# The projection of a two-layer graph attention kernel in four passes instead of two, with adjacency in three buffers

## The chip, the cores and the metric

One Trainium2 chip, 8 cores. Each core runs the same program on its own 512 of 4096 nodes (its rows of the attention), with all 4096 nodes as keys; nothing is exchanged between cores. The metric is the device time of the slowest core in microseconds, median of several executions.

## The reference

N = 4096 nodes, D = 512 features, H = 8 heads of F = 64. Layer 0 is a graph attention, layer 1 an ordinary attention under the same adjacency mask, with given keys `x2` and values `v`:

```python
hp = jnp.einsum('nd,hdf->hnf', h, W)
f_src = jnp.einsum('hnf,hf->hn', hp, a_src)
f_dst = jnp.einsum('hnf,hf->hn', hp, a_dst)
e = jax.nn.leaky_relu(f_src[:, :, None] + f_dst[:, None, :], 0.2)
att = softmax(where(adj > 0, e, -9e15))
x = layernorm(x + elu(einsum('hij,hjf->hif', att, hp)))
scores = where(adj > 0, einsum('hnd,hmd->hnm', q, k) / 8, -9e15)
x = layernorm(x + softmax(scores) @ v)
```

All in float32; adjacency is an int32 matrix of 4096 x 4096 (8 MB per core's part).

## The kernel before, in words

The layout is by tiles of 128 nodes, NT = 32 of them. Every product that has to be exact to float32 is made of float16 parts: x and W are split into a high and a low part, and three products are added (`HALVES`, L573).

**x stage.** Eight batches of x (1 MB, 4 tiles each) come in through SP's queue into four buffers (`load_x`, L414). ACT writes the high part (`x_high`, L747), DVE the low one (`x_low`, L946). PE multiplies with the weights (`project`, L573) in two halves of four heads; a block is 2 tiles, 24 matmuls. In the first half 16 columns more give f_src and f_dst, so a matmul has 272 columns, in the second 256. ACT copies a block to SBUF (`projected`, L758 and L762). The first half has its 16 blocks, one after the other, ahead of all gathering; PSUM holds two blocks, so block n waits for the copy of block n - 2.

**Masks.** Adjacency comes in 8 loads of 1 MB (`load_adj`, L421) into two buffers: X1, which is still free, and the end of mask_space. DVE turns each into float8 (`make_edges`, L961), 4 tiles (one unit) at a time. For a head and a unit, ACT computes the steps of f_src + f_dst > 0 with a Relu (`step`, L779, four instructions), DVE takes the bitwise and with the adjacency (`mask_pos`, L986) and the exclusive or for the other sign (`mask_neg`, L993). Some units have their step on DVE instead (`step_on_dve`, L979, four instructions): the fourth of each head, and in heads 1 to 6 the eighth too. Before the gathering five units' masks are made in advance (`EARLY`), and six steps of ACT stand between the copies of the first half (`STEP_AFTER`).

**Weighted values.** exp() of the leaky ReLU is a product of a factor of the source and a factor of the destination, one pair for each sign. For 8 tiles at a time (2 units) DVE multiplies hp with the factors (`weighted`, L1005), ACT writes the high part (`weighted_high`, L791), DVE the low one (`weighted_low`, L1012). The factors `ee` need the largest f_dst of all nodes: a chain DVE, PE, DVE, PE, DVE, ACT (L1177 to L1190, L880), which can start when the first half is copied.

**Gathering.** 64 units (8 heads of 8). For a unit PE runs `gather(n)` (L591), 64 matmuls with the masks as weights, 65 columns each: it waits for `uw_lo` and for both masks. Five units' masks can be held (`MASKS`): DVE's `mask_pos(n)` waits for `gat_done` of unit n - 5. The blocks of the second half stand between the units: four (`FILL`) ahead of unit 0, the other 12 after every two or three units (`PROJECT_AT`, the last after unit 27); ACT copies each five units later (`EVAC_LAG`). The order on each engine is written out by hand: on DVE a loop over 32 pairs of units (`for j in range(UCH)`), with pieces of the heads' ends in `head_slot`; on ACT and PE a loop over the 64 units. An engine works its list in order: an instruction that waits holds up all behind it.

**To the second layer.** k of the first pair of heads and then v are loaded (`load_kv`, 2 MB each) into hp_space after `weighted` 16, when the first half of hp is done with. ACT and DVE split k from unit 44 on (`K_FIRST`, `key_high`, L804, `key_low`, L1059); SP then stacks it by 8 copies within SBUF (`stack_keys`, L458) and fetches the largest key norm by way of DRAM (`spread_key_max`, L462, L465), which DVE reduces (`largest_key`, L1068) before it turns to the last head (`scale_low`, L1019). Then come the normalisation, the queries and the attention stage with 128 groups, neither of which the change touches.

## Time and profile before

| | us |
|---|---|
| runs: median (3 runs) | 575.67 |
| runs: lowest | 575.57 |
| the profiled execution | 574.76 |
| its span (slowest core, first to last instruction) | 572.9 |
| PE busy | 494.9 (86%) |
| DVE busy | 492.5 (86%) |
| ACT busy | 403.3 (70%) |

The profile is of one execution, on the slowest core (core 0). PE is TensorE's matmuls, DVE VectorE, ACT ScalarE, SP the engine whose queue issues the transfers. The cores' spans lie between 561.4 and 572.9 us at a mean granted clock of 0.945 to 0.962. An instruction's duration in the profile includes its fill; back to back, instructions on DVE and ACT start about 0.1 us earlier than the durations add up to. Matmuls overlap, so their spacing is read from starts.

### The profile page before, as it was taken

To read this page: it belongs to the slowest core of one execution; us is meant where nothing else is said; L and a number is where in the kernel's file an instruction comes from. 1 tells how busy PE (TensorE), PEld (TensorE's weight loads), DVE (VectorE), ACT (ScalarE), POOL (GpSimd) and SP (SyncE) were. 2 spreads that over 40 slices of the span, in tenths; PEclk is the share of its full clock that TensorE was granted. 3 is DMA by queue.
4 is the path that set the end of the run, shared out by engine and by line. 5 is a ranking of instruction groups with operands and counts; after the bars stand their busy time and mean duration, and the time that the engine had idled before them with its cause. 6 is when DMAs were issued, how large, how long until landed. Compare 5 with 4: busy or idle time off the path is not lost.

```text
span 572.9 us, 19293 instructions; the slowest of 8 cores (561.4 to 572.9 us)
## 1 busy us (share of the span) xinstructions
PE 494.9 (86%) x7938; PEld 379.9 (66%) x7938; DVE 492.5 (86%) x603; ACT 403.3 (70%) x509; POOL 48.7 (9%) x46
## 2 busy tenths in 40 slices
PE   1889989999997797778628999999999999999991
PEld 1668869999997796777624665656555665656551
DVE  2564679799999999999378999879996999899996
ACT  2584855989788599878335977689856977666650
POOL 2000000000000000000011005110410105120200
PEclk9879999999999799888858999999999999999997
DMA  7989740000004700006600563801583060000001
GB/s 206 302 259 299 217 153 16 10 15 10 22 3 114 203 23 13 11 2 151 157 1 1 135 140 88 239 3 32 118 206 101 1 139 21 2 1 2 2 2 73
DMA packets 33269, 50.01 MB, mean 87 GB/s; under 512 B 1944, under 2 KB 19864, under 8 KB 32672
## 3 DMA queue, kind: packets, MB, share of 16 engines
q1 hardware_dynamic: 33184, 48.79, 31.1%
q8 instruction: 64, 1.05, 0.8%
q14 instruction: 21, 0.17, 0.1%
HBM read 39.33 MB, written 1.07 MB: 71 GB/s over the span
## 4 chain that ended last, share of the span: by engine, by line
PE 59%; DVE 13%; issue 9%; DMA 9%; ACT 6%; SPq 1%; POOL 1%; DVEq 0%; POOLq 0%; ACTq 0%
PE bank L591 16%; PE bank L643 10%; PE bank L661 9%; PE bank L573 7%; PE bank L636 6%; DMA X<-in_adjT 5%; PE bank L647 5%; PE bank L665 4%; DMA mask_space<-in_xT 4%; DVE mask_space L1132 3%; ACT mask_space L779 2%; DVE mask_space L979 2%; ACT mask_space L847 2%; DVE mask_space L1125 1%; DVE mask_space L993 1%
## 5 line engine op out<-in xcount | busy, mean ns | idle before, releaser
L847 ACT ACTIVATE mask_space<-bank,shift 128x1024 f32<-128x1024 f32 x128 | 142.4, 1118 | 59.4 <-PE bank L647 40.9
L591 PE MATMUL bank<-mask_space 128*128 128x65 f16 x4096 | 144.8, 199 | 27.9 <-issue 12.6
L1132 DVE TENSOR_TENSOR mask_space<-mask_space 128x1024 f16<-128x1024 f32 x128 | 153.1, 1231 | 14.8 <-ACT mask_space L847 7.8
L591 PEld LDWEIGHTS bank<-mask_space 128*128 128x128 fp8e4 x4096 | 141.4, 101 | 31.1 <-issue 30.6
L779 ACT ACTIVATE mask_space<-src_space,dst_up 128x512 fp8e4<-128x512 f32 x200 | 126.5, 708 | 3.9 <-DVE dst_neg L957 3.9
L661 PE MATMUL bank<-x_hi_space,mask_space 128*128 128x129 f16 x1024 | 106.0, 220 | 4.8 <-DVE mask_space L1132 4.1
L661 PEld LDWEIGHTS bank<-x_hi_space,mask_space 128*128 128x128 bf16 x1024 | 91.6, 97 | 27.5 <-issue 16.0
L665 PE MATMUL bank<-x_hi_space,mask_space 128*128 128x65 f16 x1024 | 102.6, 192 | 0.0
L665 PEld LDWEIGHTS bank<-x_hi_space,mask_space 128*128 128x128 f16 x1024 | 90.3, 98 | 11.6
L573 PE MATMUL bank<-w_space,x_hi_space 128*128 128x272 f16 (+1 forms) x512 | 91.6, 284 | 5.1 <-DVE w_space L1153 2.8
L573 PE MATMUL bank<-w_space,x_lo_space 128*128 128x272 f16 (+1 forms) x256 | 72.7, 284 | 0.0
L647 PE MATMUL bank<-mask_space,maskI 128*128 128x512 fp8e4 x178 | 68.2, 383 | 0.0
L573 PEld LDWEIGHTS bank<-w_space,x_hi_space 128*128 128x128 f16 x512 | 50.4, 101 | 14.2 <-issue 5.6
L791 ACT ACTIVATE mask_space<-mask_space 128x1040 f16<-128x1040 f32 x32 | 34.9, 1089 | 29.9 <-PE bank L591 17.0
L1125 DVE SCALAR_TENSOR_TENSOR mask_space<-mask_space,adjT 128x1024 f32<-128x1024 f32 x39 | 49.8, 1278 | 3.6 <-ACT mask_space L847 3.6
L643 PE MATMUL bank<-w_space,x_lo_space 128*128 128x512 f16 x128 | 47.4, 391 | 0.0
L643 PE MATMUL bank<-w_space,mask_space 128*128 128x512 f16 x128 | 45.4, 384 | 0.0
L993 DVE TENSOR_TENSOR mask_space<-adjT,mask_space 128x512 int32<-128x512 int32 x64 | 44.1, 689 | 0.4
L1012 DVE TENSOR_TENSOR mask_space<-mask_space 128x1040 f16<-128x1040 f32 x32 | 39.6, 1238 | 0.1
L979 DVE SCALAR_TENSOR_TENSOR mask_space<-src_space,dst_neg,adjT 128x512 fp8e4<-128x512 f32 x56 | 38.3, 750 | 0.0
L986 DVE TENSOR_TENSOR mask_space<-mask_space,adjT 128x512 int32<-128x512 int32 x50 | 34.3, 686 | 4.2 <-ACT mask_space L779 4.2
L398 POOL TENSOR_TENSOR gat<-sum_space 128x256 f32<-128x256 f32 x7 | 17.7, 2522 | 153.2 <-ACT sum_space L853 153.2
(120 smaller groups left out, 484.9 us busy)
## 6 DMA issues: line engine op xcount, KB each, us to landing
mask_space<-in_xT SPq DMA_DIRECT2D x8, 1024.0 KB, 12.4
hp_space<-in_x2T SPq DMA_DIRECT2D x4, 2048.0 KB, 13.7
hp_space<-in_v SPq DMA_DIRECT2D x4, 2048.0 KB, 18.6
X<-in_adjT SPq DMA_DIRECT2D x4, 1024.0 KB, 7.5
mask_space<-in_adjT SPq DMA_DIRECT2D x4, 1024.0 KB, 7.6
x_lo_space<-x_lo_space SPq DMA_DIRECT2D x16, 256.0 KB
mask_space<-x_lo_space SPq DMA_DIRECT2D x16, 256.0 KB
src_space<-src_scratch SPq DMA_DIRECT2D x8, 256.0 KB, 3.3
```

The costliest lines, as they stand in the source:

```text
L573: last = nc.tensor.matmul(psH[half][n % 2][:, k, :], x_part[xk][:, 2 * i + k, c, :], Wh[:, wk, c, half, 0:width], start=(c == 0 and wk == ...
L591: last = nc.tensor.matmul(psU[h % 2][:, k, r * F1 : (r + 1) * F1], mask[k][:, n % MASKS, t * IB + r * P : t * IB + (r + 1) * P], uw[:, n / ...
L643: last = nc.tensor.matmul(dst, keys[:, jt * P : (jt + 1) * P], qT[:, h % 2, 1 - k, :], start=False, stop=not mask_on_pe(G))
L647: last = nc.tensor.matmul(dst, maskI[:], no_edges(g)[:, k, :], start=False, stop=True)
L661: nc.tensor.matmul(psO[:, r // 2, to : to + F1 + F], Ehi[:, G % RING, rows], vals[:, 0 : F1 + F], start=(g == 0 and k == 0 and r % 2 == 0) ...
L665: last = nc.tensor.matmul(psO[:, r // 2, to : to + F1], plo[:, G % RING, rows], vals[:, 0:F1], start=False, stop=(g == GROUPS - 1), skip_g ...
L779: last = act.activation(steps[:, n % STEPS, t * IB : (t + 1) * IB], src_bc[:, h % 2, :], ACT.Relu, bias=dst_up[:, jt, h : h + 1], scale=ST ...
L847: act.activation(E[:, G % RING, :], psS[G % 2], ACT.Exp, bias=shift[:, h : h + 1], scale=SCALE).then_inc(e_ready, 1)
L979: last = nc.vector.scalar_tensor_tensor(mpos[:, n % MASKS, t * IB : (t + 1) * IB], src_bc[:, h % 2, :], dst_neg[:, jt, h : h + 1], adjT[:, ...
L993: nc.vector.tensor_tensor(words(mneg[:, n % MASKS, :]), unit_edges(n % UNITS), words(mpos[:, n % MASKS, :]), ALU.bitwise_xor).then_inc(mne ...
L1125: nc.vector.scalar_tensor_tensor(e, e, 1.0 / EDGE, edges(g), ALU.mult, ALU.mult).then_inc(em_done, 1)
L1132: nc.vector.tensor_tensor(plo[:, G % RING, :], E[:, G % RING, :], Ehi[:, G % RING, :], ALU.subtract).then_inc(plo_done, 1)
```

## The change

The projection goes in four passes (quarters) of two heads. A block is now 4 tiles with 48 matmuls: of 144 columns in the first pass, of 128 in the others. Only the first pass, 8 blocks, and four blocks of the next stand ahead of the gathering; the other 20 stand between units 0 and 42, and ACT copies each two units later. hp has two buffers of two heads, used in turn; k is loaded after `weighted` 24, v after `weighted` 32. Adjacency is staged in X1 and two buffers of a space of its own, and only its first two units are made ahead of DVE's loop, the other six in it. One unit's masks are made ahead, and two of ACT's steps. Lines of three dots are left out.

```diff
-    HA = H // 2
-    HW = HA * F1
+    QUARTERS = 4
+    HA = H // QUARTERS
...
+    DX = D + 2 * H
...
-    HPAIRS = NT // 2
+    PB = 4
+    BLOCKS = NT // PB
...
-        hp = (view(hp_space, 0, F32, NT, HA, F1), view(x_hi_space, 0, F32, NT, HA, F1))
...
+        hp = view(hp_space, 0, F32, 2, NT, HA, F1)
+
+        Wh = view(w_space, 0, F16, 2, C, DX)
...
-            view(mask_space, MASK_BYTES - UT * IB * 4, I32, UT, IB),
+            view(adj_space, 0, I32, UT, IB),
+            view(adj_space, UT * IB * 4, I32, UT, IB),
         )
+        ADJS = len(adj_s)
...
-        psH = [
-            [bank[:, 2 * i : 2 * i + 2, 0:HX] for i in range(2)],
-            [bank[:, b, 0 : 2 * HF].rearrange("p (t d) -> p t d", t=2) for b in (6, 7)],
-        ]
+        psF = [bank[:, 2 * i : 2 * i + 2, 0 : 2 * HX].rearrange("p b (t d) -> p b t d", t=2) for i in range(2)]
+        psH = [bank[:, b, :].rearrange("p (t d) -> p t d", t=PB) for b in (6, 7)]
...
+        def columns(quarter):
+
+            return slice(0, HX) if quarter == 0 else slice(quarter * HF + 2 * H, (quarter + 1) * HF + 2 * H)
+
         FILL = 4
-        PROJECT_AT = {5 * i // 2: FILL + i for i in range(HPAIRS - FILL)}
-
-        EVAC_LAG = 5
-        EARLY = 5
-
-        STEP_AFTER = {8: 0, 9: 1, 10: 2, 12: 4, 13: 5, 15: 6}
-        PARTS = ((0, NT // 2), (NT // 2, 3 * NT // 4), (3 * NT // 4, NT))
+        LATER = (QUARTERS - 1) * BLOCKS
+        PROJECT_AT = {9 * i // 4: FILL + i for i in range(LATER - FILL)}
+
+        EVAC_LAG = 2
+        STEPS_FIRST = 2
+        PARTS = ((0, NT // 2), (NT // 2, NT))
...
-                    if m < 2:
+                    if m == 0:
                         sp.wait_ge(wa_ps, 1)
-                    need(sp, adj_made, m - 1)
-                    sp.dma_start(adj_s[m % 2], adj_v[:, m * UT : (m + 1) * UT, :]).then_inc(adj_in[m % 2], 16)
+                    need(sp, adj_made, m + 1 - ADJS)
+                    sp.dma_start(adj_s[m % ADJS], adj_v[:, m * UT : (m + 1) * UT, :]).then_inc(adj_in[m % ADJS], 16)
...
-                def load_kv(c):
+                def load_k(c):
                     if c == 0:
-                        sp.wait_ge(tw_made, UCH // 2)
+                        sp.wait_ge(tw_made, 3 * UCH // 4)
                     else:
                         sp.wait_ge(k_hi, c * PIECES)
                         sp.wait_ge(k_lo, c * PIECES)
                         sp.wait_ge(k_sq, c * PIECES)
                     sp.dma_start(k_s, x2_v[c]).then_inc(k_in, 16)
-                    need(sp, v_hi, c * PIECES)
-                    need(sp, v_lo, c * PIECES)
+
+                def load_v(c):
+                    if c == 0:
+
+                        sp.wait_ge(tw_made, UCH)
+                    else:
+                        sp.wait_ge(v_hi, c * PIECES)
+                        sp.wait_ge(v_lo, c * PIECES)
...
-                for m in range(2):
-                    load_adj(m)
                 sp.wait_ge(src_out, 16)
                 load_src(0)
                 load_src(1)
-                for m in range(2, UNITS):
+                for m in range(UNITS):
                     load_adj(m)
                 sp.wait_ge(adj_made, UNITS)
                 sp.dma_start(X1[:], own_v).then_inc(own_in, 16)
                 for h in range(2, 6):
                     load_src(h)
-                load_kv(0)
+                load_k(0)
                 load_src(6)
                 load_src(7)
+                load_v(0)
                 stack_keys(0)
                 spread_key_max(0)
                 for c in range(1, PAIRS):
-                    load_kv(c)
+                    load_k(c)
+                    load_v(c)
...
-                def project(half, i):
-
-                    n = half * HPAIRS + i
-                    width = HF if half else HX
-                    if half == 0:
-                        pe.wait_ge(x_lo, 2 * i // SUB + 1)
-                    if i == 0:
-
-                        pe.wait_ge(w_lo, half + 2)
+                def project(quarter, i):
+
+                    n = quarter * BLOCKS + i
+                    if quarter == 0:
+                        pe.wait_ge(x_lo, i + 1)
+                    if n in (0, BLOCKS):
+
+                        pe.wait_ge(w_lo, quarter + 2)
                     need(pe, hp_sb, n - 1)
-                    for k in range(2):
+                    for k in range(PB):
                         for c in range(C):
                             for wk, xk in HALVES:
                                 last = nc.tensor.matmul(
-                                    psH[half][n % 2][:, k, :], x_part[xk][:, 2 * i + k, c, :], Wh[:, wk, c, half, 0:width],
+                                    psF[n % 2][:, k // 2, k % 2, :] if quarter == 0 else psH[n % 2][:, k, :],
+                                    x_part[xk][:, PB * i + k, c, :], Wh[:, wk, c, columns(quarter)],
                                     start=(c == 0 and wk == xk), stop=(c == C - 1 and xk == 1),
                                 )
                     last.then_inc(hp_ps, 1)
+
+                def project_later(i):
+                    project(1 + i // BLOCKS, i % BLOCKS)
...
-                for i in range(HPAIRS):
+                for i in range(BLOCKS):
                     project(0, i)
-                    if i == SUB - 1:
-
-                        pe.wait_ge(hp_sb, SUB // 2)
+                    if i == 1:
+
+                        pe.wait_ge(hp_sb, 1)
                         for r in range(SUB):
                             last = nc.tensor.transpose(psX[0:H, r * P : (r + 1) * P], fall[:, r, 0, :], ident[:])
                         last.then_inc(f_turned, 1)
-                project(1, 0)
+                project_later(0)
                 pe.wait_ge(f_chain, 1)
                 nc.tensor.transpose(psT[0:H, 0:P], f_top[:], ident[:]).then_inc(f_turned, 1)
-                project(1, 1)
                 pe.wait_ge(f_chain, 3)
                 nc.tensor.transpose(psT[:, P : P + H], row_bc[:], ident[0:H, 0:H]).then_inc(f_turned, 1)
-                for i in range(2, FILL):
-                    project(1, i)
+                for i in range(1, FILL):
+                    project_later(i)
                 for n in range(MU):
                     gather(n)
                     i = PROJECT_AT.get(n)
                     if i is not None:
-                        project(1, i)
+                        project_later(i)
...
-                def projected(half, i):
-
-                    n = half * HPAIRS + i
+                def projected(quarter, i):
+
+                    n = quarter * BLOCKS + i
                     act.wait_ge(hp_ps, n + 1)
                     if n == 0:
                         act.wait_ge(consts, 5)
-                    last = act.activation(
-                        hp[half][:, 2 * i : 2 * i + 2, :, 0:F], psH[half][n % 2][:, :, 0:HF].rearrange("p t (h f) -> p t h f", f=F), ACT.Copy
-                    )
-                    if half == 0:
+                    if quarter > 1 and i == 0:
+
+                        act.wait_ge(tw_made, (quarter - 1) * HA * CHUNKS)
+                    to = hp[:, quarter % 2, PB * i : PB * i + PB, :, 0:F]
+                    if quarter:
+                        last = act.activation(to, psH[n % 2].rearrange("p t (h f) -> p t h f", f=F), ACT.Copy)
+                    else:
+                        for b in range(2):
+                            act.activation(to[:, 2 * b : 2 * b + 2], psF[n % 2][:, b, :, 0:HF].rearrange("p t (h f) -> p t h f", f=F), ACT.Copy)
                         last = act.activation(
-                            fall[:, 2 * i : 2 * i + 2].rearrange("p t k h -> p t (k h)"), psH[0][n % 2][:, :, HF:HX], ACT.Copy, scale=1.0 / W_UP
+                            fall[:, PB * i : PB * i + PB].rearrange("p (b t) k h -> p b t (k h)", b=2), psF[n % 2][:, :, :, HF:HX],
+                            ACT.Copy, scale=1.0 / W_UP,
                         )
                     last.then_inc(hp_sb, 1)
+
+                def projected_later(i):
+                    projected(1 + i // BLOCKS, i % BLOCKS)
...
-                for i in range(XB - 2, HPAIRS):
-                    projected(0, i)
-                    if i in STEP_AFTER:
-                        step(STEP_AFTER[i])
-                projected(1, 0)
+                projected(0, BLOCKS - 2)
+                projected(0, BLOCKS - 1)
+                step(0)
+                step(1)
+                projected_later(0)
                 act.wait_ge(w_made, 2)
                 act.activation(ee[:, :, :, 0], dd, ACT.Exp, bias=lgs[:]).then_inc(ee_made, 1)
                 act.activation(ee[:, :, :, 1], dd, ACT.Exp, bias=lgs[:], scale=SLOPE).then_inc(ee_made, 1)
-                projected(1, 1)
                 act.wait_ge(share_made, 1)
                 act.activation(low_share[:], low_share[:], ACT.Exp).then_inc(share_made, 1)
                 weighted_high(0)
+                projected_later(1)
                 for n in range(MU):
                     if n % 2 == 0 and n // 2 + 1 < UCH:
                         weighted_high(n // 2 + 1)
-                    if n < 2:
-                        projected(1, 2 + n)
-                    if n not in STEP_AFTER.values() and not step_on_dve(n):
+                    if n < FILL - 2:
+                        projected_later(2 + n)
+                    if n >= STEPS_FIRST and not step_on_dve(n):
                         step(n)
                     i = PROJECT_AT.get(n - EVAC_LAG)
                     if i is not None:
-                        projected(1, i)
+                        projected_later(i)
...
-                    half = h // HA
-                    if w == 0:
-                        dve.wait_ge(hp_sb, HPAIRS)
-                    if h == HA:
-                        dve.wait_ge(hp_ones, q + 1)
+                    if h % HA == 0:
+                        dve.wait_ge(hp_sb, h // HA * BLOCKS + (q + 1) * CT // PB)
...
-                        tw[:, w % 2], hp[half][:, tiles, h % HA, :].unsqueeze(2).to_broadcast([P, CT, 2, F1]),
...
-                make_edges(0)
-                make_edges(1)
                 destinations(0)
-                make_edges(2)
-                for n in range(EARLY):
-                    mask_pos(n)
-                    if n == 1:
-                        destinations(1)
-                    if 3 + n < UNITS - 1:
-                        make_edges(3 + n)
-                    mask_neg(n)
-
-
-                dve.wait_ge(hp_sb, HPAIRS)
+                dve.wait_ge(hp_sb, BLOCKS)
                 nc.vector.tensor_reduce(f_top[:], fall[:, :, 1, :].rearrange("p t h -> p h t"), AX_X, ALU.max).then_inc(f_chain, 1)
-                destinations(2)
+                destinations(1)
                 dve.wait_ge(f_turned, 2)
                 nc.vector.tensor_reduce(row_top[:], psT[0:H, 0:P], AX_X, ALU.max).then_inc(f_chain, 1)
                 dve.wait_ge(f_chain, 2)
                 nc.vector.tensor_copy(row_bc[:], row_top[:].to_broadcast([H, P])).then_inc(f_chain, 1)
-                make_edges(UNITS - 1)
+                make_edges(0)
...
+                mask_pos(0)
+                mask_neg(0)
                 dve.wait_ge(ee_made, 2)
                 dve.wait_ge(src_out, 16)
                 weighted(0)
+                make_edges(1)
+                weighted_low(0)
                 weighted(1)
-                weighted_low(0)
...
-                    if n >= EARLY:
+                    if n:
                         mask_pos(n)
                     head_slot(4 * j)
                     if j + 1 < UCH:
                         weighted_low(j + 1)
-                    if n >= EARLY:
+                    if n:
                         mask_neg(n)
                     head_slot(4 * j + 1)
-                    if n + 1 >= EARLY:
-                        mask_pos(n + 1)
-                    if UCH // 2 <= j + 3 < UCH // 2 + CHUNKS:
-
-                        q = (j + 3) % CHUNKS
-                        dve.wait_ge(hp_sb, HPAIRS + (q + 1) * CT // 2)
-                        nc.vector.memset(hp[1][:, q * CT : (q + 1) * CT, :, F:F1], W_UP).then_inc(hp_ones, 1)
+                    mask_pos(n + 1)
+                    if n + 2 < UNITS:
+                        make_edges(n + 2)
                     if j + 3 < UCH:
                         weighted(j + 3)
                     head_slot(4 * j + 2)
-                    if n + 1 >= EARLY:
-                        mask_neg(n + 1)
+                    mask_neg(n + 1)
                     head_slot(4 * j + 3)
+                    if n + 3 < UNITS:
+                        make_edges(n + 3)
...
-    nc = bass.Bass("TRN2", target_bir_lowering=False)
+    nc = bass.Bass("TRN2", target_bir_lowering=False, dynamic_dma_scratch_size=1024)
```

## Rows read from the trace of the kernel before

**Rows 1.** Busy time by stretch: length, PE, PEld, DVE, ACT, POOL, PEclk, DMA share, GB/s.

```profile
140.00:182.00 42.00, 42.00 (x1052) 40.65 (x1049) 41.31 (x66) 35.08 (x55) 0.00 (x0) 1.00 0.07 16
...
240.00:258.00 18.00, 13.14 (x319) 12.64 (x316) 18.00 (x27) 13.45 (x20) 0.00 (x0) 0.83 0.01 2
```

**Rows 2.** Timeline of DVE, x stage: start, length, instruction, idle before.

```profile
31.44 2.29 DVE L946 TENSOR_TENSOR x_lo_space<-mask_space,x_hi_space 128x2048 f16<-128x2048 f32 x1 [2.81 <-ACT x_hi_space L747]
...
43.42 2.29 DVE L946 TENSOR_TENSOR x_lo_space<-mask_space,x_hi_space 128x2048 f16<-128x2048 f32 x1 [0.84 <-ACT x_hi_space L747]
```

**Rows 3.** x stage: two rows of PE's timeline, and one stretch (as rows 1).

```profile
27.86 0.40 PE L573 MATMUL bank<-w_space,x_hi_space 128*128 128x272 f16 x2
...
28.21 0.40 PE L573 MATMUL bank<-w_space,x_hi_space 128*128 128x272 f16 x2
...
38.00:40.00 2.00, 2.00 (x16) 1.55 (x15) 2.00 (x2) 1.60 (x1) 0.00 (x0) 0.81 1.17 294
```

**Rows 4.** Waits from 45.7 to 81 us: us in total, times, longest.

```profile
DVE adjT L961 <- DMA X<-in_adjT: 8.4, 4, 4.8
...
DVE tops L1185 <- PE bank L706: 1.1, 1, 1.1
```

**Rows 5.** Timeline of DVE, chain ahead of the loop: its first instruction, the loop's first.

```profile
75.80 0.57 DVE L1177 TENSOR_REDUCE f_top<-fall 128x8 f32<-128x256 f32 x1
...
86.68 1.24 DVE L1012 TENSOR_TENSOR mask_space<-mask_space 128x1040 f16<-128x1040 f32 x1
```

**Rows 6.** Timeline of PE: two units, the start of a block, three units.

```profile
90.29 4.16 PE L591 MATMUL bank<-mask_space 128*128 128x65 f16 x128
94.29 0.38 PE L573 MATMUL bank<-w_space,x_hi_space 128*128 128x256 f16 x2
...
96.91 6.16 PE L591 MATMUL bank<-mask_space 128*128 128x65 f16 x192
```

**Rows 7.** Timeline of PE, attention: first and last of 16 matmuls in turn.

```profile
340.87 0.22 PE L661 MATMUL bank<-x_hi_space,mask_space 128*128 128x129 f16 x1
...
341.54 0.19 PE L665 MATMUL bank<-x_hi_space,mask_space 128*128 128x65 f16 x1
```

**Rows 8.** Groups by shape, 20 to 290 us: count, busy us, mean ns, idle before.

```profile
L779 ACT ACTIVATE mask_space<-src_space,dst_up 128x512 fp8e4<-128x512 f32 x200 | 126.5, 708 | 3.9 <-DVE dst_neg L957 3.9
L573 PEld LDWEIGHTS bank<-w_space,x_hi_space 128*128 128x128 f16 x512 | 50.4, 101 | 14.2 <-issue 5.6
...
L791 ACT ACTIVATE mask_space<-mask_space 128x1040 f16<-128x1040 f32 x32 | 34.9, 1089 | 29.9 <-PE bank L591 17.0 <-DVE mask_space L1005 12.7
L986 DVE TENSOR_TENSOR mask_space<-mask_space,adjT 128x512 int32<-128x512 int32 x50 | 34.3, 686 | 4.2 <-ACT mask_space L779 4.2
...
L758 ACT ACTIVATE x_hi_space<-bank 128x512 f32<-128x512 f32 x16 | 9.2, 581 | 3.3 <-PE bank L573 3.2
L961 DVE TENSOR_SCALAR adjT<-X 128x2048 fp8e4<-128x2048 int32 x4 | 4.9, 1227 | 8.4 <-DMA X<-in_adjT 8.4
```

**Rows 9.** Timeline of DVE: mask_pos of units 8, 42 and 45.

```profile
102.80 0.69 DVE L986 TENSOR_TENSOR mask_space<-mask_space,adjT 128x512 int32<-128x512 int32 x1 [2.81 <-ACT mask_space L779]
...
209.31 0.69 DVE L986 TENSOR_TENSOR mask_space<-mask_space,adjT 128x512 int32<-128x512 int32 x1
...
219.20 0.66 DVE L986 TENSOR_TENSOR mask_space<-mask_space,adjT 128x512 int32<-128x512 int32 x1
```

**Rows 10.** End of the gathering: timelines of SP's queue (stack_keys) and of DVE.

```profile
258.36 8.11 SPq L458 DMA_DIRECT2D x_lo_space<-x_lo_space  x8
...
280.21 0.42 DVE L1068 TENSOR_REDUCE kx<-fall 128x2 f32<-128x256 f32 x1 [2.85 <-DMA fall<-kmax_scratch]
288.34 0.43 DVE L1019 TENSOR_TENSOR scaled<-bank,low_share 128x260 f32<-128x260 f32 x1 [7.71 <-PE bank L591]
```

**Rows 11.** While k and v come in: one stretch (as rows 1), and PE's timeline.

```profile
182.00:184.00 2.00, 0.61 (x20) 0.52 (x17) 2.00 (x3) 0.64 (x1) 0.00 (x0) 1.00 1.01 331
...
188.68 6.27 PE L591 MATMUL bank<-mask_space 128*128 128x65 f16 x125 [6.07 <-issue]
```

More of the change, by code:

```diff
@@ L272, in gat_then_attention @@
         wa_ps = sem("wa_ps")
-        adj_in = named("adj_in", 2)
+        adj_in = named("adj_in", ADJS)
         adj_made = sem("adj_made")
@@ L856, in outputs, with weights_high @@
                     ).then_inc(o_out, 1)
-                def weights_high(half):
-                    act.wait_ge(w_in[half], 16)
-                    act.activation(Wh[:, 0, :, half, 0:HF], Wsb[:, half], ACT.Copy, scale=W_UP).then_inc(w_hi, 1)
+                def weights_high(later):
+                    act.wait_ge(w_in[later], 16)
+                    if later:
+                        act.activation(Wh[:, 0, :, HX:DX], Wsb[:, :, HF:D], ACT.Copy, scale=W_UP).then_inc(w_hi, 1)
+                    else:
+                        act.activation(Wh[:, 0, :, 0:HF], Wsb[:, :, 0:HF], ACT.Copy, scale=W_UP).then_inc(w_hi, 1)
                 weights_high(0)
@@ L866, in _ @@
                 act.wait_ge(wa_ps, 1)
-                act.activation(Wh[:, 0, :, 0, HF:HX], psW, ACT.Copy, scale=1.0 / W_UP).then_inc(w_hi, 1)
+                act.activation(Wh[:, 0, :, HF:HX], psW, ACT.Copy, scale=1.0 / W_UP).then_inc(w_hi, 1)
                 for b in range(1, XB):
```

39 lines of the change are left out of this document (20 added, 19 removed).

## The prediction

> **What bounds the kernel now.** I read the busy time by stretch first [rows 1]. From 140 to 182 us, where projection blocks stand between the gathering units, PE and DVE are both full (42.00 and 41.31 of 42.00 us). In 240 to 258 DVE is full at 18.00 of 18.00 and PE is at 13.14. So the gathering stage has two limits: PE together with DVE while blocks are left, DVE after them. The end of DVE's loop is read in front of its next wait: the row at 280.21 was idle for 2.85 us, so the loop ended at 277.36 [rows 10]. What follows (the last normalisation and the attention stage) is not touched by the diff, so I price the change at this point and carry the difference to the end.
>
> Then I read the timelines of DVE and PE from the last x batch on. x_low of the last batch ends at 45.7 us [rows 2], but the first gathering unit starts only at about 86, since PE has the 16 blocks of the first half and four of the second ahead of it. In that time DVE has idle time, 8.4 us of it in four waits for adjacency [rows 4], and after it the chain for the row tops, from 75.80 to the start of the loop at 86.68 [rows 5].
>
> **The change part by part.** *Projection before the gathering.* A first-pass matmul now has 144 columns instead of 272. At the full clock three 272-column matmuls take 0.35 us (27.86 to 28.21), 117 ns each [rows 3]; less 128 columns at 2.4 GHz that is 63 ns, and a block of 48 matmuls 3.0 us. Batches 3 to 7 end between 33.7 and 45.7 us [rows 2], five of them some 3 us apart, so PE idles now and then for x. In this stretch the granted clock was 0.81 already with PE full [rows 3]; at 0.81 a block takes 3.7 us. Five blocks from 33.7 on end at 52.2 at that clock and, waiting for x where it is late, at 49.3 at the full one. I take the middle, 50.75, and 0.95 for the evacuation (two copies of half the width and the small one): 51.7.
>
> Then DVE's chain. Before, it needed 86.68 - 75.80 = 10.9 us from the maximum to the loop. New in it: mask_pos(0) and mask_neg(0) (0.6 each from start to start), make_edges(1) (1.15 so), and PE's first turn, which now stands behind a whole block whose copy it doesn't need (0.9 later). Gone: the wait of 1.1 us for the second turn [rows 4], as no block stands ahead of it any more. ACT makes step(0), step(1), a copy and ee in 6.4 us from 51.7, about when DVE has its masks: no cost. Sum 10.9 + 1.2 + 1.15 + 0.9 - 1.1 = 13.0. Loop start 64.7 instead of 86.68: 22.0 us earlier. gather(0) starts with uw_lo(1), 2.3 us ahead of it, at 62.4.
>
> *What DVE does in its loop.* Before: 277.36 - 86.68 = 190.7 us. Off: the four writes of ones with their waits, 1.0; its idle time for ACT's steps, 4.2 [rows 8]. On: the masks of units 1 to 4 (4 x 1.2, and 2.05 more since unit 3 is a DVE step), 6.85, and six make_edges (1.15 net of 1.23, [rows 8]), 6.9. Sum 199.2: on DVE's pace alone the loop ends at 263.9.
>
> *What PE does in its loop.* A unit of 64 matmuls takes 2.00 us (90.29 to 94.29 for two, [rows 6]). A block before was 24 matmuls of 256 columns, 2.62 us (94.29 to 96.91, [rows 6]); now it is 48 of 128 columns. The nearest rows are the attention's: 8 matmuls of 129 and 7 of 65 columns, each with an f16 or bf16 weight load of its own, between 340.87 and 341.54, 0.67 us; less 7 x 31.2 ns that is 56.5 ns each [rows 7]. I take 56 ns, 2.69 us per block; bounds 2.56 (128 columns at 2.4 GHz, worked out from the 256-column row without its overhead) and 4.85 (every load's 101 ns in the open, [rows 8]). The loop now has 20 blocks, not 12, until unit 42, not 27. From gather(0): 62.4 + 43 x 2.00 + 20 x 2.69 = 202.2. In units 0 to 7 PE waits for DVE, which has edges, masks and a DVE step there (16.1 us for units 2 to 5 against PE's 13.4; over the eight units I count 5.5 us of idle): 207.7. From unit 8 (DVE at 91.3, PE at 94.6) to unit 42 DVE needs what it needed before, 209.31 - 102.80 less the writes of ones and its small idles, about 104.5 [rows 9], so it would be at 195.8. PE comes to unit 42 at 203.0, 7 us later: PE is the bound there.
>
> The Trainium skill (TensorE: Matmul & The Clock Gate, Back-to-back issue gap) says that a stream of weight load and matmul sustains about 81 ns per matmul at 128 columns. By it a block would take 3.9 us and the forecast would be 24 us later; the 129-column rows [rows 7] speak against it.
>
> *The evacuation two units behind.* Before, ACT copied a block out five units after PE was told to make it; now two. ACT works in order: behind the waiting copy stand the weighted parts and the Relu steps, and DVE's masks wait for these. After the end of a block at unit m, unit m+3 needs 0.48 copy + 0.98 weighted_high (even units only) + 2.45 step + 0.1 + 0.6 mask = 4.6, with the starts about 5.0 us [rows 8]. Where the next block comes only at m+3, PE has two units, 4.0 us, to cover this: 1.0 us is lost at units 18 and 36, nothing at 9 (no weighted part) and 27 (DVE step). Where a block stands in between there is 6.7 us of cover. Cost 2.0 us; bounds 0 and 1.7 for each of 20 blocks.
>
> *k and v.* k (2 MB) is loaded after weighted(23), about unit 41, no longer after unit 24, and v after weighted(31). Before, while k and v came in at 331 GB/s, PE stood still from 182.6 to 188.68 with no releaser, then took 50 ns per matmul (125 in 6.27 us) instead of 31 [rows 11]: its next instructions came late while the transfers ran, as I read it. DVE was not stopped then. Now this falls into PE-bound time. Half the bytes; bounds 0 and 6.1 + 2.4 for the slow clock, I take 2.0. PE ends the last block at 211.7.
>
> *From there.* ACT waits for that copy at unit 44, then key_high (0.94) and step(45): copy, key, step and starts are 4.2 us, mask_pos(45) starts at 215.9. Before it started at 219.20 and the loop ended 58.2 us later [rows 9, 10]. Now 215.9 + 58.2 = 274.1, 3.3 us earlier.
>
> *The end of the stage.* Before, DVE sat from 280.6 to 288.34 waiting for PE [rows 10], which was slowed by the next k and v. Now v stands in the queue ahead of the stack of keys (8 copies, 8.1 us to issue) and the key maximum, and largest_key stands on DVE ahead of the last head. From the first stack copy to the maximum it took 21.9 us [rows 10]. v is issued 14.4 us before DVE's loop end; with 2 MB at the 331 GB/s that the DMA reached [rows 11] (6.3 us) the maximum is there 10 to 13.8 us after the loop end, against 11.0 for PE before. I take 0; bounds -1 and +3.
>
> *Adjacency in three buffers.* The first three loads have no wait among them; the waits [rows 4] go, but lie in time in which PE was the bound. In the loop a buffer comes free three units (over 9 us) before it is used again, which a load of 1 MB can meet at the rate above (3.2 us and its start). I cost this at nothing; the cover is thin, and a late load costs DVE its lateness.
>
> **Sum.** The profiled execution took 574.76 us (span 572.9): 574.76 - 3.3 = 571.5. The median of the runs shown is 575.67, 0.9 above it: 572.4 us. So most of the 22.0 us gained ahead of the loop comes back as work in it (13.8 us more on DVE, 21 us more blocks on PE).
>
> **The rivals.**
> A. *The loop runs at DVE's pace.* PE's idle time is smaller than I count, the copies find their blocks ready. For it: DVE idled just 4.2 us in a loop with a coupling of this kind. Against: 139.8 us of PE work until the last block, 203.0 against 195.8 at unit 42. Then the end is 13.5 earlier: 562.2 us.
> B. *The transfers bite.* The full stall of 6.1 and 2.4 us of slow clock at k (6.5 more than counted), key_high waits for k, and the key maximum 3 us late behind v: 572.4 + 9.5 = 582.
> C. *Slower: each copy at two units' lag stops the three engines.* ACT's order makes DVE's masks late after every block, since DVE is often 1.15 us into another instruction: 5.7 against 4.0 us, 1.7 lost at the 18 blocks not counted: +30, 602 us. It decides from 0.22 us per block. Against it: a block in between covers it in three intervals of four.
> D. *Narrow matmuls are bound by their weight loads.* At 101 ns each [rows 8] instead of 56: 20 x 48 x 45 ns = 43 us: 615. Against it: 129-column matmuls at 56.5 ns [rows 7], and 31 ns per matmul with its load [rows 6]. (The page named above would give a milder case of this.)
>
> **Chances.** Forecast 0.48 (its own range 566 to 579), A 0.25, B 0.15, C 0.09, D 0.03. This kernel's measurement can tell about 2%: under 564.2 lies most of A and a little of the forecast, 0.25; over 587.2 C and D, 0.12; the rest 0.63. The range takes in A and B: 560 to 584.
>
> **What would show it.** First gathering matmul at 61 to 64 us; x-stage clock below 1.0; 48-matmul blocks of 2.7 us; DVE waits on ACT's steps around units 8 to 45 with ACT waiting for the projection; the projection done at 208 to 215; DVE full from unit 45; a PE gap during k. Wrong if the loop ends before 266 (A), or if the projection's copies release most of ACT's idle time in each block (C).

## The result, and the profile after

The changed kernel is slower: 594.28 us (592.44 to 594.9), 1.0344 times the time before, with a 95% interval of 1.0314 to 1.0375 (the medians shown give 1.032). Some executions of every kernel, the one before too, have one die at a lower granted clock and take some per cent longer; the ratios leave these out. The forecast was 572.4 us in a range of 560 to 584, so the result lies outside it, on the other side. The profiled execution has a span of 592.3 us on its slowest core (core 4) against 572.9 before: 19.4 us more.

I read the front of the stage first, in the timelines of DVE and PE of the kernel after (start, length, instruction, idle before and its releaser):

```profile
52.17 0.59 DVE L1187 TENSOR_REDUCE f_top<-fall 128x8 f32<-128x256 f32 x1 [5.38 <-ACT fall L781]
...
65.33 1.24 DVE L1032 TENSOR_TENSOR mask_space<-mask_space 128x1040 f16<-128x1040 f32 x1
```

```profile
62.17 0.27 PE L584 MATMUL bank<-w_space,x_hi_space 128*128 128x128 f16 x2 [0.95 <-ACT hp_space L777]
...
64.84 2.16 PE L606 MATMUL bank<-mask_space 128*128 128x65 f16 x64
```

DVE's loop starts at 65.33, where it had started at 86.68 [rows 5]: the 21 us ahead of the loop are really gained. A block of 48 matmuls lies between 62.17 and 64.84: 2.67 us, 56 ns per matmul. What comes behind is told by the waits (us in total, times, longest us):

```profile
ACT hp_space L777 <- PE bank L584: 47.5, 18, 6.0
...
DVE mask_space L1009 <- ACT mask_space L802: 27.3, 16, 4.6
PE bank L606 <- DVE mask_space L1016: 12.1, 21, 0.9
...
PE bank L606 <- DVE mask_space L1002: 10.4, 9, 1.8
PE bank L606 <- DVE mask_space L1009: 4.9, 7, 1.1
```

Each of the three engines waits for the next one. ACT waits 47.5 us for the projection's blocks, to copy them. DVE waits 27.3 us for ACT's steps; before it was 4.2 us, and DVE waited for nothing else in its loop for long [rows 8]. PE waits 27.4 us for DVE's masks (12.1 + 10.4 + 4.9), where it was 14.8 before. It is so on every core: DVE's waits for steps are 23.1 to 28.4 us after the change, 3.8 to 4.5 before. The busy time by stretch shows the same; its columns are those of [rows 1]:

```profile
100.00:140.00 40.00, 35.81 (x883) 35.24 (x880) 34.30 (x50) 26.04 (x42) 0.00 (x0) 0.96 0.03 10
140.00:182.00 42.00, 38.25 (x1009) 37.77 (x1006) 36.26 (x54) 31.89 (x50) 0.00 (x0) 0.99 0.05 14
```

From 140 to 182 us PE is at 38.25 of 42.00 and DVE at 36.26, where they had 42.00 and 41.31. No engine is the bound any more, though none is idle for long: what bounds is the chain through all three. The longest of DVE's 16 waits, in the timelines of ACT, DVE and PE:

```profile
186.85 0.60 ACT L777 ACTIVATE hp_space<-bank 128x512 f32<-128x512 f32 x1 [3.50 <-PE bank L584]
187.35 1.08 ACT L811 ACTIVATE mask_space<-mask_space 128x1040 f16<-128x1040 f32 x1
188.33 2.54 ACT L802 ACTIVATE mask_space<-src_space,dst_up 128x512 fp8e4<-128x512 f32 x4
```

```profile
190.97 0.69 DVE L1009 TENSOR_TENSOR mask_space<-mask_space,adjT 128x512 int32<-128x512 int32 x1 [4.65 <-ACT mask_space L802]
191.58 1.23 DVE L1032 TENSOR_TENSOR mask_space<-mask_space 128x1040 f16<-128x1040 f32 x1
192.73 0.68 DVE L1016 TENSOR_TENSOR mask_space<-adjT,mask_space 128x512 int32<-128x512 int32 x1
193.33 2.73 DVE L1002 SCALAR_TENSOR_TENSOR mask_space<-src_space,dst_neg,adjT 128x512 fp8e4<-128x512 f32 x4
```

```profile
193.27 2.16 PE L606 MATMUL bank<-mask_space 128*128 128x65 f16 x64
196.21 1.16 PE L606 MATMUL bank<-mask_space 128*128 128x65 f16 x32 [0.78 <-DVE mask_space L1002]
197.96 0.22 PE L606 MATMUL bank<-mask_space 128*128 128x65 f16 x2 [0.59 <-DVE mask_space L1016]
```

ACT has stood at a copy for 3.50 us, until the block ends at 186.85. Weighted part and step behind it end at 190.87, and only then can DVE make its next mask; it has idled for 4.65 us. PE doesn't feel that at once: two units and another block keep it busy until 193.27. But DVE has lost 4.65 us of its lead, and at 196.21 and 197.96, at its next long piece (a step on DVE, 2.73 us), PE waits for it. The block itself was slow here: 3.4 us, as its first matmuls took 107 ns each, at the 1.2 GHz level of the clock, behind waits of PE of 1.17 and 0.60 us.

The end of the stage, in the timelines of DVE and SP:

```profile
291.89 0.42 DVE L1074 SCALAR_TENSOR_TENSOR X<-elu,X 128x256 f32<-128x256 f32 x1
307.72 0.42 DVE L1088 TENSOR_REDUCE kx<-fall 128x2 f32<-128x256 f32 x1 [15.41 <-DMA fall<-kmax_scratch]
308.06 0.42 DVE L1039 TENSOR_TENSOR scaled<-bank,low_share 128x260 f32<-128x260 f32 x1
```

```profile
277.38 0.38 SPq L451 DMA_DIRECT2D hp_space<-in_v  x1
277.92 16.23 SPq L469 DMA_DIRECT2D x_lo_space<-x_lo_space  x8
294.26 1.11 SPq L473 DMA_DIRECT2D kmax_scratch<-kmx  x1
301.34 0.32 SPq L476 DMA_DIRECT2D fall<-kmax_scratch  x1
```

The loop ends at 307.72 - 15.41 = 292.3, 14.9 us later than the 277.36 before. Then DVE waits 15.41 us for the key maximum and goes straight on to the last head at 308.06, 15.8 us behind the loop; before, 10.98 us passed from the end of the loop to the same place (277.36 to 288.34, [rows 10]), and what ended it was PE. That is 4.8 us more. The issue of the eight stack copies behind the load of v takes 16.23 us where it took 8.11. Loop and tail, 14.9 and 4.8, are the 19.4 us by which the span grew, to 0.3 us; nothing of size moved behind them.

The loop itself is 292.3 - 65.3 = 227.0 us long, of which 27.3 are the waits: 199.7 us of DVE's own work.

### The profile page after: what moved, and what is told of

Read it like the earlier page. It is cut to its first block, busy times and chain, and to the rows that moved or that the text cites. A ratio compares the mean times of both kernels' runs of the same rounds, so it can differ in the third digit from the quotient of the medians.

```text
span 592.3 us, 20822 instructions; the slowest of 8 cores (586.6 to 592.3 us)
## 1 busy us (share of the span) xinstructions
PE 499.2 (84%) x8706; PEld 397.6 (67%) x8706; DVE 491.6 (83%) x597; ACT 402.7 (68%) x509; POOL 48.9 (8%) x46
## 4 chain that ended last, share of the span: by engine, by line
PE 48%; DVE 17%; ACT 12%; issue 12%; DMA 6%; SPq 3%; DVEq 1%; POOL 1%; ACTq 0%; POOLq 0%
PE bank L584 10%; PE bank L658 8%; PE bank L676 8%; ACT mask_space L802 6%; PE bank L606 6%; PE bank L651 5%; PE bank L662 4%; PE bank L680 4%; DVE mask_space L1152 4%; DMA mask_space<-in_xT 4%; DVE mask_space L1002 3%; SPq L469 3%; ACT mask_space L811 2%; ACT mask_space L867 2%; DVE mask_space L1145 2%
## 5 line engine op out<-in xcount | busy, mean ns | idle before, releaser
L606 PE MATMUL bank<-mask_space 128*128 128x65 f16 x4096 | 147.0, 197 | 31.0 <-DVE mask_space L1016 12.1
L584 PE MATMUL bank<-w_space,x_hi_space 128*128 128x128 f16 (+1 forms) x1024 | 97.4, 228 | 7.3 <-DVE w_space L1174 3.0
L584 PE MATMUL bank<-w_space,x_lo_space 128*128 128x128 f16 (+1 forms) x512 | 95.4, 228 | 0.0
L584 PEld LDWEIGHTS bank<-w_space,x_hi_space 128*128 128x128 f16 x1024 | 83.1, 102 | 8.0 <-issue 8.0
L1009 DVE TENSOR_TENSOR mask_space<-mask_space,adjT 128x512 int32<-128x512 int32 x50 | 34.2, 683 | 27.4 <-ACT mask_space L802 27.3
L584 PEld LDWEIGHTS bank<-w_space,x_lo_space 128*128 128x128 f16 x512 | 52.2, 102 | 0.0
L777 ACT ACTIVATE hp_space<-bank 128x512 f32<-128x512 f32 x24 | 14.2, 595 | 47.6 <-PE bank L584 47.5
## 6 DMA issues: line engine op xcount, KB each, us to landing
hp_space<-in_x2T SPq DMA_DIRECT2D x4, 2048.0 KB, 12.1
hp_space<-in_v SPq DMA_DIRECT2D x4, 2048.0 KB, 16.5
```

The source lines that it names most:

```text
L584: last = nc.tensor.matmul(psF[n % 2][:, k // 2, k % 2, :] if quarter == 0 else psH[n % 2][:, k, :], x_part[xk][:, PB * i + k, c, :], Wh[:, ...
L606: last = nc.tensor.matmul(psU[h % 2][:, k, r * F1 : (r + 1) * F1], mask[k][:, n % MASKS, t * IB + r * P : t * IB + (r + 1) * P], uw[:, n / ...
```

## The experiments

Two theories stood for most of the loss. *Lag*: it comes from the copies two units behind. *Work*: it comes from the 20 blocks of 48 matmuls and the masks in the loop, whatever the lag. Beside them, the wait for the key maximum. Each experiment's ratio is to the kernel before, with a 95% interval. The expectations number the kernels: the first has the copies five units behind, the second the later key maximum, the fourth both, the fifth the closer blocks and the sixth the later keys, each of these two on top of the fourth.

**Copies five units behind, as before.** Since the last copy now falls behind the first key norms, which use the same bank of PSUM, PE's first key norms wait for all copies.

```diff
-        EVAC_LAG = 2
+        EVAC_LAG = 5
...
+                    if c == 0 and i == 0:
+                        pe.wait_ge(hp_sb, QUARTERS * BLOCKS)
```

> The changed kernel with its projection blocks copied out five units behind PE instead of two. Theory 1 (the early copy makes ACT wait for PE, ACT's steps come late, DVE's masks late, and PE waits for these: a ring of three engines): ACT's wait for the projection falls from 47 us to under 15, DVE's wait for steps in its loop from 27 us to under 8, the loop ends at about 274 instead of 292, time ratio to the kernel before 1.00 to 1.01 instead of 1.034. Theory 2 (PE has more work in this stretch, 20 blocks instead of 12, and DVE only mirrors PE): DVE's waits change their name but stay, the loop ends at 288 or later, ratio 1.025 or more.

Measured: 0.9991 (0.9952 to 1.003). The waits of this kernel, and the row behind the loop in DVE's timeline:

```profile
DVE kx L1090 <- DMA fall<-kmax_scratch: 14.8, 1, 14.8
...
DVE mask_space L1011 <- ACT mask_space L804: 11.7, 2, 9.6
```

```profile
288.81 0.42 DVE L1090 TENSOR_REDUCE kx<-fall 128x2 f32<-128x256 f32 x1 [14.80 <-DMA fall<-kmax_scratch]
```

DVE's 16 waits for a step are two, and the loop ends at 274.0, 18.3 us earlier than with the lag of two. The lag theory holds for most of the loss: the kernel is level with the one before. One of the two waits left is 9.6 us long, more than I expected for all of them; the wait for the key maximum is untouched at 14.8.

**The key maximum reduced later.** `largest_key(0)` is moved on DVE from ahead of the last head's `scale_low` to where its value is first used.

```diff
-                largest_key(0)
                 scale_low(LAST)
...
+                largest_key(0)
                 bound(0)
```

> The changed kernel with DVE's reduction of the largest key norm moved from in front of the last head to in front of its use. Theory (v ahead of the stack of keys in the queue makes the maximum late, and DVE's order makes the last head wait for it): DVE turns to the last head when PE ends, about 7 us after its loop instead of 15.7; 8 to 9 us faster than the changed kernel, ratio about 1.019. Rival (the stack of keys itself is late too, and scores wait for it): the wait moves to PE or DVE before the first scores, gain under 3 us.

Measured: 1.0255 (1.0187 to 1.0323). In DVE's timeline the last head now follows the loop, and waits for PE:

```profile
306.91 0.43 DVE L1039 TENSOR_TENSOR scaled<-bank,low_share 128x260 f32<-128x260 f32 x1 [13.02 <-PE bank L606]
```

The intervals of this kernel and of the changed one touch, so that anything came back isn't told by the times; the 8 to 9 us expected didn't show in them. On this core, the slowest, a second wait of nearly the same length stands behind the key maximum, for PE. PE is late itself: its issue stopped three times, for 2.27, 2.40 and 4.42 us, with no releaser. On the other seven cores DVE waits only 4.0 to 9.9 us for PE. The median core of an execution takes 578.7 to 585.3 us, where it was 587.9 to 590.1: most cores gain, by up to 10 us, and the slowest, which is the metric, hardly does.

**The lag of two in the kernel before.** The rival to the lag theory is that only the new blocks make the lag matter.

```diff
-        EVAC_LAG = 5
+        EVAC_LAG = 2
```

> The kernel before with its blocks copied out two units behind PE instead of five, nothing else. Theory 1: DVE's wait for ACT's steps in the loop rises from 4 us to 12 to 20 us, the kernel is 8 to 15 us slower, ratio 1.015 to 1.026. Theory 2 (the lag is harmless; the cost is in the added PE work): ratio within 0.995 to 1.005.

Measured: 1.0263 (1.0197 to 1.0329), with 12 blocks in the loop instead of 20. Its waits:

```profile
ACT x_hi_space L758 <- PE bank L573: 33.2, 12, 5.0
...
DVE mask_space L986 <- ACT mask_space L779: 18.0, 9, 6.2
```

The price per block is 18.0 - 4.2 = 13.8 us over 12 blocks, 1.2 us. After the change the waits are 27.3 over 20, 1.4 us, and what the lag alone adds (23.2, measured below) is 1.2 us. So the lag costs the kernel before as much for each block; the four passes only have more blocks to pay for.

**Both repairs.** The edits of the first two experiments together.

> Both edits of the first two kernels of this call together. If both theories hold and add: 26 us faster than the changed kernel, ratio 0.985 to 0.995. If the ring of engines is only replaced by PE as the bound, 1.00 to 1.015.

Measured: 0.9877 (0.9803 to 0.9951). From 100 to 182 us PE and DVE are both full again. Beside the lag alone (0.9991) the later key maximum is now worth 1.1%, with intervals that just don't touch: where DVE waited 14.80 us for it, it waits 6.95 for PE. What is left, in ACT's timeline, DVE's behind it, and DVE's behind the loop:

```profile
211.65 1.06 ACT L826 ACTIVATE x_lo_space<-hp_space 128x1024 f16<-128x1024 f32 x1 [9.20 <-PE bank L584]
```

```profile
215.26 0.69 DVE L1011 TENSOR_TENSOR mask_space<-mask_space,adjT 128x512 int32<-128x512 int32 x1 [9.35 <-ACT mask_space L804]
...
282.60 0.43 DVE L1041 TENSOR_TENSOR scaled<-bank,low_share 128x260 f32<-128x260 f32 x1 [6.95 <-PE bank L606]
```

`key_high` writes where the low part of x lies, which the projection's last block still reads. It stands on ACT at unit 44; PE runs some units behind ACT and is only at that block. The step behind it waits as well, and DVE loses 9.35 us. Two ways to remove that follow: end the blocks earlier, or split the keys later.

**The blocks closer together**, one after every second unit, the last after unit 38 instead of 42.

```diff
-        PROJECT_AT = {9 * i // 4: FILL + i for i in range(LATER - FILL)}
+        PROJECT_AT = {2 * i: FILL + i for i in range(LATER - FILL)}
```

> Lag 5 and the late key maximum (the fourth kernel), with a projection block after every second unit, so that the last stands after unit 38 instead of 42. There ACT's key_high at unit 44 waited 9.2 us for the last block and DVE 9.3 us for the step behind it. Theory (the wait is only for the last block's place in PE's order): both waits fall below 2 us, 6 to 9 us faster than the fourth kernel, ratio 0.972 to 0.98. Rival (PE is full up to there, so what is done sooner makes the units late): the wait moves to DVE's masks or to PE, gain under 2 us, ratio 0.985 or more.

Measured: 0.9798 (0.9761 to 0.9835). The long wait is gone, but DVE now waits eight times for steps, 7.9 us in all. The interval overlaps that of the kernel it started from.

**The keys split three units later.** The second way, on the kernel with both repairs.

```diff
-        K_FIRST = {44 + 3 * i: i for i in range(PIECES)}
+        K_FIRST = {47 + 3 * i: i for i in range(PIECES)}
```

> The fourth kernel with the four pieces of the first keys split three units later (47 to 56 instead of 44 to 53). The same wait is given three more units, 6 us of PE: DVE's wait of 9.3 us falls to 3 us or less, 5 to 9 us faster than the fourth kernel, ratio 0.973 to 0.98. Rival: the stack of keys starts 9 us later and is then what the first scores wait for; gain under 2 us.

Measured: 0.968 (0.9635 to 0.9725), 558.74 us, better than expected and the lowest ratio of the study. Its waits in the loop, its busy time by stretch, and the row behind the loop:

```profile
DVE mask_space L1011 <- ACT mask_space L804: 2.3, 2, 1.4
...
ACT hp_space L779 <- PE bank L584: 3.1, 4, 1.1
```

```profile
140.00:182.00 42.00, 42.00 (x1125) 42.00 (x1121) 42.00 (x63) 35.15 (x54) 0.00 (x0) 1.00 0.09 16
```

```profile
273.12 0.43 DVE L1041 TENSOR_TENSOR scaled<-bank,low_share 128x260 f32<-128x260 f32 x1 [7.83 <-PE bank L606]
```

The loop ends at 273.12 - 7.83 = 265.3, 12.1 us earlier than before the change; it is, within about 1 us, at DVE's own work plus 2.3 us of waiting. Both ways together were tried as well:

> The sixth kernel with a block after every second unit. Both edits remove the same wait of key_high for the last block, so they don't add: ratio 0.964 to 0.974. If denser blocks stop DVE for themselves (7.9 us of short waits in the fifth kernel): 0.975 to 0.985.

It gave 0.976 (0.9701 to 0.9819), with 7.2 us in nine waits of DVE: the closer blocks give nothing once the keys are later, and bring short waits of their own. That they cost anything in time isn't told by the intervals, which overlap.

**The lag alone, from the best kernel.** In the kernels with lag five so far other things had changed too, so the disputed term is measured from here, with lags of three and of two in place of five (the wait ahead of the first key norms falls away with them).

> The sixth kernel with a lag of three units instead of five. The kernel with lag three of the call before had DVE waits of 11.6 us, 4.9 of them at the key split, which are gone here. Theory (PE's three units cover ACT's chain): 2 to 6 us slower than the sixth kernel, ratio 0.971 to 0.98.

> The sixth kernel with the lag of the change, two units. If the ring of engines is the cause by itself: DVE waits 20 to 27 us for ACT's steps, its loop ends 18 to 24 us later than the sixth kernel's, ratio 1.00 to 1.012. If lag and key split only hurt together: below 0.985.

| units behind | ratio | DVE waits for steps, us (times) | ACT waits for the projection, us |
|---|---|---|---|
| 5 | 0.968 (0.9635 to 0.9725) | 2.3 (2) | 3.1 |
| 3 | 0.9786 (0.9728 to 0.9843) | 6.7 (6) | 27.7 |
| 2 | 1.0117 (1.0082 to 1.0152) | 25.5 (15) | 47.4 |

This is the cleanest reading of the term. From five to two, DVE waits 23.2 us longer, its loop ends 24.5 us later (289.8 against 265.3), and the span grows from 557.6 to 578.8, 21.2 us; the ratios differ by 0.044, 25 us. Every core shows it: 0.6 to 4.3 us of waits at a lag of five, 20.7 to 26.2 at two. ACT may wait much with little harm (27.7 us at a lag of three cost DVE only 4.4 us more, and about 6 us of time by the ratios): the step from three to two is what hurts.

**A lag of three in the changed kernel**, with the key maximum later, had been tried before that.

> The changed kernel with the late key maximum and a lag of three units instead of two (two gave 1.0255, five 0.988). By the chain copy, weighted part, step, mask of 5.0 to 5.7 us against PE's cover of three units, 6.0 us at least: nearly all of the gain of lag five, ratio 0.985 to 0.998. If the cover must hold ACT's whole work of the units between as well, a good part of the loss stays: 1.003 to 1.018.

Its four runs lay between 568.79 and 581.56 us, too far apart for a ratio, so neither expectation is told by the time. In its profile DVE waits 11.6 us in eight parts for steps: no more than the 11.4 in two parts at a lag of five, but only 4.9 of them at the key split, where it was 9.3.

**v behind the key maximum.** From the kernel with the lag of five, `load_v(0)` moved behind `spread_key_max(0)` in SP's queue.

```diff
                 load_src(6)
                 load_src(7)
-                load_v(0)
                 stack_keys(0)
                 spread_key_max(0)
+                load_v(0)
```

> Lag 5 with the key maximum at its old place (the first kernel), and v loaded behind the stack of keys and the key maximum instead of ahead of them. Theory (v ahead in the queue makes the maximum late): the 8 stack copies are issued in 8 to 9 us instead of 15.5, DVE's wait for the maximum falls from 14.8 us to 0 to 5, and DVE waits for PE instead; ACT waits for v in exchange. Rival (the maximum is late for its own round trip through DRAM): its wait stays above 10 us.

It ran twice, 573.09 and 593.50 us, which gives no ratio. Timelines of SP, DVE and ACT of the first, and before them SP's row of the kernel it started from:

```profile
259.61 15.45 SPq L469 DMA_DIRECT2D x_lo_space<-x_lo_space  x8
```

```profile
255.13 8.13 SPq L469 DMA_DIRECT2D x_lo_space<-x_lo_space  x8
```

```profile
279.65 0.42 DVE L1090 TENSOR_REDUCE kx<-fall 128x2 f32<-128x256 f32 x1 [5.48 <-DMA fall<-kmax_scratch]
```

```profile
287.43 3.90 ACT L843 ACTIVATE x_hi_space<-hp_space 128x1024 f16<-128x1024 f32 x4 [16.76 <-DMA hp_space<-in_v]
```

With v behind it, the stack starts 4.5 us earlier, as SP no longer waits for `weighted` 32 ahead of it, its issue takes 8.13 us again instead of 15.45, and DVE's wait falls from 14.80 to 5.48. But v is now late for ACT, by 16.76 us, and the span of 571.4 us is only 2.0 under that of the kernel it started from. So v ahead of the stack makes the maximum late, by its start and by its issue; to reduce the maximum later costs less than to move v. With the keys three units later the slow issue goes too: there 8.2 us lie between v and the stack, and the stack takes 7.94 us although v is ahead of it.

**Adjacency in two buffers.** From the best kernel, the third buffer taken away.

```diff
             view(adj_space, 0, I32, UT, IB),
-            view(adj_space, UT * IB * 4, I32, UT, IB),
```

> The sixth kernel (lag 5, late key maximum, keys three units later: ratio 0.968) with adjacency in two buffers instead of three. A buffer then comes free two units before its next use, 5.5 to 6 us, where a load of 1 MB landed in 5.5 to 6.7 us. Theory (the third buffer covers the landing): DVE waits for adjacency by 1 to 2 us in each of the five or six loads in its loop, 3 to 8 us slower than the sixth kernel, ratio 0.974 to 0.982. Rival (two are enough, the loads hide in the units): ratio 0.965 to 0.971.

Measured: 0.9738 (0.9684 to 0.9792). This overlaps the 0.968 (0.9635 to 0.9725) with three, so the times don't settle it. DVE waits for adjacency only at 54.95 and 84.01 us, 0.80 and 0.95 us, and the spans are 558.1 and 557.6. The waits expected at each of five or six loads are not there; by the trace the third buffer is worth 1 or 2 us at most.

## Why the prediction was wrong

*What held.* The x stage: quarter 0 copied at 52.1 (51.7 said). DVE's loop start: 65.33 (64.7). The block: 2.67 us (2.69); the Trainium skill (TensorE: Matmul & The Clock Gate, Back-to-back issue gap) gives about 81 ns for a matmul of 128 columns with its weight load, and the trace doesn't agree: 56 ns. That refutes D as well, which took 101. First gathering matmul: 64.84 (61 to 64 said, 62.4 in the sum), a little late, since DVE was ready but PE still had a block to finish. DVE's work in the loop: 199.7 us (199.2). Adjacency: DVE never waited for it. Behind the stage nothing of size moved.

*The step that failed: "The evacuation two units behind".* It was priced at 2.0 us, with 1.0 us lost at two units. Measured from lag five to two in the same kernel it is 23.2 us of waiting for DVE and 21.2 us of span. In the changed kernel nearly all of the delay is there by unit 45, whose first mask was forecast for 215.9 and came 16.5 us later:

```profile
232.41 0.69 DVE L1009 TENSOR_TENSOR mask_space<-mask_space,adjT 128x512 int32<-128x512 int32 x1 [3.97 <-ACT mask_space L802]
```

The last block ended at about 228, not at 211.7, and the loop at 292.3, not at 274.1. These last 18.2 us and the 4.8 at the end of the stage are the miss of the profiled execution (593.94 against 571.5), to 0.6 us.

The chain behind the block was read rightly: 4.6 us were said from the end of a block to the next mask, and the turn shown above takes 4.8 (186.85 to the mask's end at about 191.66). What was wrong is whose time it costs. I compared the chain with what PE has to do in the meantime (4.0 us, or 6.7 with a block in between) and took all that PE covers as free. But DVE had 199 us of work of its own in a stage that I forecast at 209, so it could lose only some 10 us; and a chain that PE covers still holds DVE, which can't be further ahead of PE than this chain allows. The code says how far that is: the copy of the block at unit m stands on ACT behind the step of unit m + 2, so no later step of ACT, and no mask made from it, can be made before PE has ended that block. Masks for five units can be held (`MASKS`), but at a block DVE gets only two units ahead of PE. With a lag of five the masks behind the copy have to wait for PE by `MASKS` anyway. This is argued from the code; the waits of 25.5 and 2.3 us at the two lags agree with it. In the turn above PE is covered, DVE idles for 4.65 us, and PE pays at the next step that DVE makes. "Where a block stands in between there is 6.7 us of cover" is the sentence that failed: DVE waited 16 times, not at the two units.

The rival C named this mechanism and its place, and its point of decision, 0.22 us per block (for which it gives no working), lay far under the 1.2 to 1.4 measured. I gave it 0.09 with the same argument, that a block covers it. Its size was too high: 1.7 us at each of 18 more blocks, 602 us against 594.

*Mis-sized: the end of the stage.* Taken at 0 with +3 as its upper bound, it was 4.8. The key maximum was expected 10 to 13.8 us behind the loop and came 15.41 behind it, though the loop itself ended 18 us later than forecast. The missing part is the issue of the stack: I carried its 8.1 us over from before, and behind v's 2 MB it took 16.2.

*Mis-sized: k,* within its bounds. It was taken at 2.0 us. The gap in PE's issue alone, in the last projection block, is that long:

```profile
225.24 0.29 PE L584 MATMUL bank<-w_space,x_hi_space 128*128 128x128 f16 x2 [2.01 <-issue]
```

Behind the gap the granted clock fell to 0.50, the 1.2 GHz level, and 21 matmuls took 107 ns each; the block took 5.95 us instead of 2.67, 3.3 us more. ACT's longest wait, 6.0 us, is for this block.

*Hidden behind the lag and the end of the stage, and in neither sum:* `key_high` needs the projection's last block. I counted it as a step of 4.2 us behind that block. With a lag of five the copy no longer stands in front of it, and it becomes DVE's longest wait, 9.35 us. Moving it three units took the ratio from 0.9877 to 0.968.

*Where the gain went.* 21 us earlier start; 9.0 us more in DVE's loop ahead of any wait for a step (199.7 against 190.7, which had 4.2 us of such waits in it) and 27.3 us of waits leave the loop's end 14.9 us later. Without the waits, in the best kernel, the loop ends at 265.3: that is the 263.9 of the rival A and most of the 2.3 us of waits. The four passes with a schedule that fits them are 3% faster than the kernel before; two constants and the place of one reduction hid it. How much of the 3% is the four passes' own isn't shown, since the two later places were not tried in the kernel before. Its trace has little to give there: a wait of 2.85 us for the maximum, with one of 7.71 for PE right behind it [rows 10].

What stays open: how much of the time between 0.9877 and 0.968 is the 9.35 us wait alone (1.6% of the time before) and how much is scatter, the exact worth of the third buffer, and why PE's issue stops while large loads run.

## What to carry to other kernels

Where engines feed each other in a ring and two of them are over 90% full, price an early wait by the fullest engine, not by the one that is being fed: a wait on ACT that PE covers can still take time from DVE that comes back nowhere. Let the consumer of a product stand far enough behind it in its own order that it doesn't wait at all, and when a schedule gets more such products, look at that distance first. Put a reduction that nobody needs yet behind the work that others wait for, and ask of each moved load what it puts itself in front of in its queue.

## What the runs showed of the hardware

A stream of float16 matmuls of 128 columns, each with its own weight load, ran at 56 ns each, hardly slower than 128 columns at the full clock of 2.4 GHz. The same eight copies within SBUF took 8.1 us to issue alone, 12.8 to 16.2 us right behind a load of 2 MB in the same queue, and 7.9 to 9.7 us where 8.2 us lay between load and copies. PE's own issue stopped for 2.0 us while 2 MB came in, for 6.07 us while 4 MB did, and for 2.27, 2.40 and 4.42 us near v's load and the stack of keys, with no releaser in the trace; I have no experiment that shows why.
